# Zero matmuls and new batches in the last attention, gated weights made earlier, a scan in four parts

## The edit

In the last attention the 16 heads are dealt to banks and batches by a table. The two lone batches of one head (before: heads 0-2, 3, 4-6, 7, 8-10, 11, 12-14, 15) become two batches of four, and more scores of later heads ride beside them. The turned maxima move from bank 3 to a corner of bank 7. Matmuls of zeros are put in: in the idle lanes beside the first scores of heads 4 to 7, and between batches. Two stretches of `keep_warm` before the first scores are cut from 5 and 6 to 3 and 2 matmuls. The splitting of the maxima in two bf16 parts goes from VectorE to GpSimd, and the last `mT3` copy from ScalarE to VectorE. GpSimd makes both gated MLP weights, their biases and the scan's decay during the second attention instead of between the norms, and its residual sums wait until the `xn` tiles are written. The scan runs in parts of 256, 256, 256 and 128 columns, each started as its input is there, with the output rotation of the first half between the third and the fourth.

```diff
@@ tensor engine @@
-            keep_warm(6, 5)
+            keep_warm(6, 3)
             l3_qkT(1)
-            keep_warm(0, 6)
+            keep_warm(0, 2)
...
+        ST3_HEADS = (1, 2, 3, 0, 5, 6, 7, 4, 9, 10, 11, 8, 13, 14, 15, 12)
+        ST3_BANK = (4, 5, 6, 4, 5, 6, 4, 5, 6, 4, 5, 0, 4, 5, 6, 1)
...
+            def zeros_beside(h):
+                for g in ((h + 2) % G3, (h + 3) % G3):
+                    rows = slice(LANE * g, LANE * g + LANE)
+                    for i in range(2):
+                        mm(bank(4 + g).rearrange("p (a q) -> p a q", q=P), zeros[rows, :],
+                           zeros[rows, :].unsqueeze(1).to_broadcast([LANE, 4, P]))
...
             l3_first(range(0, 4))
-            l3_first(range(4, 7))
+            keep_warm(4, 3)
+            keep_warm(5, 0)
+            keep_warm(6, 0)
+            claim(eng, 7, "os3", 2)
+            for h in range(4, 8):
+                l3_first((h,))
+                zeros_beside(h)
             eng.wait_ge(sem("consts3"), 3)
             l3_turn_max(0)
-            l3_keys((0, 1, 2), (7,))
-            l3_first((8, 9))
-            l3_keys((3,), (10,))
+            keep_warm(5, 2)
+            l3_keys((0, 1, 2), (8,))
+            zero_matmuls(7, 2)
             l3_turn_max(1)
-            l3_keys((4, 5, 6), (11,))
+            l3_keys((3,), (9, 10, 11))
+            eng.wait_ge(sem("mT3"), 2)
+            zero_matmuls(7, 3)
+            l3_keys((4, 5, 6), (12,))
             eng.wait_ge(sem("vv"), 2 * G)
             eng.wait_ge(sem("ones_v"), 4)
             l3_values(0)
-            l3_first((12, 13))
-            l3_keys((7,), (14,))
             l3_turn_max(2)
-            l3_keys((8, 9, 10), (15,))
+            l3_keys((7,), (13, 14, 15))
+            l3_keys((8, 9, 10, 11))
             l3_values(1)
-            l3_keys((11,))
             l3_turn_max(3)
-            l3_keys((12, 13, 14))
+            claim(eng, 2, "oT", G + 1)
+            zero_matmuls(2, 2)
+            l3_keys((12, 13, 14, 15))
             l3_values(2)
-            l3_keys((15,))
             l3_tokens(False)
             l3_values(3)
             l3_tokens(True)
@@ gpsimd @@
             tt(bres[:, 0, :], W("rout1"), gcols(0), ALU.mult).then_inc(sem("gated_b"), 1)
+            for n in range(2):
+                tt(wff2g[n][:, :, :], W(f"wff2_{n + 1}").rearrange("p (c f) -> p c f", c=4), gcols(1 + 2 * n, 4), ALU.mult)\
+                    .then_inc(sem("gated_w"), 1)
+                tt(bres[:, n + 1, :], W(f"rff2_{n + 1}"), gcols(1 + 2 * n), ALU.mult).then_inc(sem("gated_b"), 1)
+            ...                                     # decay, moved here from behind norm_factors(1)
             norm_pow(1)
-            tt(wff2g[0][:, :, :], ...
-            tt(bres[:, 1, :], ...
             eng.wait_ge(sem("gated_b"), 2)
+            eng.wait_ge(sem("xn"), NT * 2)
             residual(1, bres[:, 1, :])
             norm_factors(1)
...
             norm_pow(2)
-            tt(wff2g[1][:, :, :], ...
-            tt(bres[:, 2, :], ...
             norm_pow(3)
             eng.wait_ge(sem("gated_b"), 3)
+            eng.wait_ge(sem("xn"), NT * 4)
             residual(3, bres[:, 2, :])
             norm_pow(4)
             eng.wait_ge(sem("xr"), G * 3 + 1)
+            eng.wait_ge(sem("xn"), NT * 5)
             tt(Xb[:, 0, :], X[:, 0, :], W("rao"), ALU.add).then_inc(sem("xb"), 1)
+            for e in range(NG3):
+                ...
+                pool.tensor_copy(ms3[:, e, 0:P:LANE], nm3[:, hs]).then_inc(sem("ms3_high"), 1)
+                eng.wait_ge(sem("ms3_high"), e + 1)
+                tt(ms3[:, e, 1:P:LANE], nm3[:, hs], ms3[:, e, 0:P:LANE], ALU.subtract).then_inc(sem("ms3"), 1)
             norm_pow(5, 1)
@@ vector @@
             for b in range(G):
                 ...                                 # ua, ub, uw of half b
+                eng.wait_ge(sem("scan_in"), b + 1)
+                if b == 0:
+                    eng.wait_ge(sem("decay"), 2)
+                scan(b, half(b), xs[:, TG - 1:TG] if b else 0.0)
+            scan(2, half(0), xs[:, T - 1:T])
+            eng.wait_ge(sem("scan"), 3)
+            rotate_out(0)
+            scan(3, slice(TG, TG + P), xs[:, TG - 1:TG])
+            eng.wait_ge(sem("scan"), 4)
+            rotate_out(1)
-            dve.tensor_tensor_scan(xs0[:, P:T], step[:, P:T], uw[:, P:T], 0.0, ALU.mult, ALU.add).then_inc(sem("scan"), 1)
-            eng.wait_ge(sem("scan"), 1)
-            dve.tensor_tensor_scan(xs[:, :], step, uw[:, :], xs0[:, T - 1:T], ALU.mult, ALU.add).then_inc(sem("scan"), 1)
-            for b in range(G):
-                tt(xr[:, half(b)], xs[:, half(b)], eri[:, half(b)], ALU.mult).then_inc(sem("rotout"), 1)
...
             for h in range(H3):
                 l3_maximum(h)
-                if h % G3 == G3 - 1:
-                    l3_parts(h // G3)               # the copy and the subtraction that GpSimd now does
+            eng.wait_ge(sem("m3_tr"), NG3)
+            dve.tensor_copy(mt3[:, NG3 - 1, :], turned_max3()).then_inc(sem("mT3"), 1)
@@ scalar @@
-            for h in range(H3):
-                if h % G3 == 0:
-                    l3_mT(h // G3)
-                l3_exp(h)
+            ...                                     # l3_mT(0), exps 0-2, l3_mT(1), exps 3-6, l3_mT(2), exps 7-15
```

More of the change, by code:

```diff
@@ L180, in build_program @@
         early[1] = 0
-        ua, ub, uw, xs, xs0, xr = (carve(early, [P, T]) for n in range(6))
+        ua, ub, uw, xs, spare, xr = (carve(early, [P, T]) for n in range(6))
         after_scan = early[1]
@@ L251, in turned_max3 @@
         def turned_max3():
-            return bank(3)[:, 0:P // 2].bitcast(BF16)
-        def st_bank(h):
-            return 4 + h % 3
+            return bank(7)[:, 3 * P:3 * P + P // 2].bitcast(BF16)
+        ST3_HEADS = (1, 2, 3, 0, 5, 6, 7, 4, 9, 10, 11, 8, 13, 14, 15, 12)
+        ST3_BANK = (4, 5, 6, 4, 5, 6, 4, 5, 6, 4, 5, 0, 4, 5, 6, 1)
         Q3_BANK, K3_BANK = 5, (2, 3)
@@ L307, in keep_warm, with zero_matmuls @@
                     eng.wait_ge(sem(freed[k][0]), freed[k][1])
+                zero_matmuls(k, n)
+            def zero_matmuls(k, n):
                 for i in range(n):
@@ L684, in l3_scores @@
                     eng.wait_ge(sem("max3"), h - G3 + 1)
-                if h % G3 == G3 - 1 and h >= G3:
-                    eng.wait_ge(sem("mT3"), h // G3)
             def l3_score(h, kt=None):
@@ L695, in l3_turn_max, with l3_keys @@
                 pe.transpose(turned_max3(), ms3[:, e, :], identb[:, :]).then_inc(sem("m3_tr"), 1)
-            def l3_keys(heads, beside=()):
-                for h in heads:
-                    claim(eng, st_bank(h), "exp3", h + 1)
+            def l3_keys(places, beside=()):
+                for n in places:
+                    claim(eng, ST3_BANK[n], "exp3", n + 1)
                 for h in beside:
                     l3_scores(h)
-                for h in heads:
-                    eng.wait_ge(sem("mT3"), h // G3 + 1)
-                    mm(bank(st_bank(h)).rearrange("p (k q) -> p k q", q=P), onesb[lane(h), :],
+                eng.wait_ge(sem("mT3"), places[0] // G3 + 1)
+                for n in places:
+                    h = ST3_HEADS[n]
+                    mm(bank(ST3_BANK[n]).rearrange("p (k q) -> p k q", q=P), onesb[lane(h), :],
                        mt3[lane(h), h // G3, :].unsqueeze(1).to_broadcast([LANE, NT, P]), True, False)
                 for kt in range(NT):
-                    for h in heads:
-                        last = mm(bank(st_bank(h))[:, tile_cols(kt)], kT3[lane(h), tile_cols(kt)], qm3[lane(h), h // G3, :],
+                    for n in places:
+                        h = ST3_HEADS[n]
+                        last = mm(bank(ST3_BANK[n])[:, tile_cols(kt)], kT3[lane(h), tile_cols(kt)], qm3[lane(h), h // G3, :],
                                   False, kt == NT - 1)
@@ L718, in l3_values @@
             def l3_values(e):
-                if e == 0:
-                    claim(eng, 7, "os3", 2)
                 if e == NG3 - 1:
@@ L725, in l3_values @@
                 for kt in range(NT):
-                    for g in range(G3):
-                        h = e * G3 + g
-                        last = mm(bank(7)[PAD * g:PAD * g + PAD, tile_cols(e)], v3[:, kt, h, :], p3[:, h % NP3, kt, :],
+                    for n in range(e * G3, (e + 1) * G3):
+                        h = ST3_HEADS[n]
+                        g = h % G3
+                        last = mm(bank(7)[PAD * g:PAD * g + PAD, tile_cols(e)], v3[:, kt, h, :], p3[:, n % NP3, kt, :],
                                   kt == 0, kt == NT - 1)
@@ L771, in _ @@
             keep_warm(7, 3)
-            claim(eng, 3, "oT", G + 1)
             eng.wait_ge(sem("otok3"), 2)
-            pe.transpose(bank(3)[:, 0:P], o3[:, :, :].rearrange("p h d -> p (h d)"), ident)\
+            pe.transpose(bank(2)[:, 0:P], o3[:, :, :].rearrange("p h d -> p (h d)"), ident)\
                 .then_inc(sem("oT_mm"), 1)
```

(70 more changed lines are left out.)

## The program it belongs to

```python
# x: (2, 512, 128); cond: (2, 128). Four layers, one after the other.
# layer 0: graph attention over the first 20 tokens, two directions
# layer 1: adaptive-norm block: windowed attention (8 heads), gated; MLP 128->512->128, gated
h = rmsnorm(x) * scale1 * (1 + sc) + sh
x = x + gate_a * (window_attention(h) @ W_out + b_out)
x = x + gate_m * (gelu(h2 @ W_ff1 + b_ff1) @ W_ff2 + b_ff2)
# layer 2: state-space block: h = Lam_bar * h_prev + B_bar u over all 512 tokens; MLP, gated
xs = scan(lambda s, u: Lam_bar * s + u, Bu)            # complex, 32 states
x = x + gate_s * (2 * Re(xs @ C) + D_diag * u)
x = x + gate_m2 * (gelu(ln(x) ... @ W1 + b1) @ W2 + b2)
# layer 3: attention with 16 heads of 8, all 512 keys, then a SwiGLU MLP
q, k, v = rope(...), rope(...), ...
attn = softmax(q @ k.T / sqrt(8))
x = x + (attn @ v) @ w_ao + b_ao
a, g = split(rmsnorm(x) @ w_fc + b_fc); x = x + (a * silu(g)) @ w_fo + b_fo
```

## The kernel as it stood

| | |
|---|---|
| time, two runs | 148.3 and 152.93 us (median 150.61) |
| time of the profiled execution | 146.77 us, its span 144.6 us |
| span of cores 0 to 7 | 144.6, 141.7, 141.8, 141.8, 142.1, 141.9, 144.5, 143.9 us |
| granted TensorE clock of cores 0 to 7 | 0.965, 0.987, 0.988, 0.988, 0.987, 0.988, 0.976, 0.964 |
| busy: PE, DVE, ACT, POOL | 127.2, 94.2, 61.2, 36.3 us |
| last attention on core 0: first scores start | 105.85 us |
| the second half of `kT` copied, its `qm` made | 104.66 + 0.37 us, 103.76 + 0.68 us |
| turns of the maxima 0, 1, 2, 3 on core 0 start | 110.14, 116.14, 122.38, 126.95 us |
| PE idle for the first half of the scan's output | 1.08 us, ends 83.73 us |
| PE idle for `xn`, second half, three norms | 1.30 us at 65.44, 1.12 us at 77.39, 0.90 us at 90.56 |

### Profiler output for the unedited kernel

How to read it: one execution, slowest core, us unless ns; L and a number is a source line. 1 busy time by engine, 2 the same in 40 slices (tenths; PEclk the granted TensorE clock), 3 DMA queues, 4 the chain that set the end, 5 groups by cost and what they waited for, 6 DMA issues and landing times.

```text
span 144.6 us, 2671 instructions; the slowest of 8 cores (141.7 to 144.6 us)
## 1 busy us (share of the span) xinstructions
PE 127.2 (88%) x984; PEld 89.9 (62%) x984; DVE 94.2 (65%) x253; ACT 61.2 (42%) x127; POOL 36.3 (25%) x67
## 2 busy tenths in 40 slices
PE   7999998999997998978986886999978979878893
PEld 2267887995653575837943543896625867766462
DVE  0498899959889995679966977147839434603322
ACT  4256048286657675647121004802250425547130
POOL 1053268330175900169043015013000000000110
PEclk9999999999999999999999999999998557999999
DMA  3999999100000000000000000000000000000000
GB/s 112 210 265 335 289 317 324 69 0 0 7 0 0 0 0 5 0 2 0 0 2 0 5 0 0 0 0 0 5 0 0 0 5 0 5 0 0 0 5 18
DMA packets 2536, 7.15 MB, mean 49 GB/s; under 512 B 236, under 2 KB 1500, under 8 KB 2268
## 3 DMA queue, kind: packets, MB, share of 16 engines
q1 hardware_dynamic: 2380, 6.72, 15.6%
q10 hardware_dynamic: 144, 0.27, 0.5%
HBM read 6.92 MB, written 0.07 MB: 48 GB/s over the span
## 4 chain that ended last, share of the span: by engine, by line
PE 34%; issue 33%; DVE 24%; POOL 4%; ACT 3%; POOLq 0%; DVEq 0%
PE pp L302 29%; DVE early L1135 3%; POOL rstd L990 3%; DVE xn L1141 3%; DVE window L1135 2%; DVE col L1135 2%; PE pp L561 1%; DVE bsum L1135 1%; PE pp L474 1%; DVE X L1135 1%; ACT early L889 1%; DVE st L1358 1%; PE pp L378 1%; DVE early L1498 1%; DVE mx L1444 1%
## 5 line engine op out<-in xcount | busy, mean ns | idle before, releaser
L990 POOL TENSOR_TENSOR rstd<-var,mhalf 128x2 f32<-128x2 f32 (+1 forms) x11 | 7.5, 683 | 76.6 <-DVE var L1141 76.5
L302 PE MATMUL pp<-zeros 128*128 128x512 bf16 x82 | 22.4, 403 | 1.5 <-POOL zeros L992 1.0
L805 ACT ACTIVATE hT<-pp,shf,scl 128x256 f32<-128x256 f32 (+1 forms) x11 | 6.1, 554 | 28.4 <-PE pp L474 28.4
L1543 DVE TENSOR_REDUCE nm<-pp 128x1 f32<-128x512 f32 x16 | 10.3, 686 | 9.7 <-PE pp L302 9.7
L970 ACT ACTIVATE window<-pp 128x512 f32<-128x512 f32 x16 | 8.7, 598 | 12.3 <-PE pp L302 12.3
L302 PEld LDWEIGHTS pp<-zeros 128*128 128x128 bf16 x82 | 8.2, 103 | 9.1 <-issue 2.3
L302 PE MATMUL pp<-kT,early 32*128 32x128 f32 (+1 forms) x62 | 12.8, 494 | 0.9 <-DVE nm L1543 0.9
L302 PEld LDWEIGHTS pp<-early,kT 32*128 32x128 f32 x128 | 11.1, 247 | 0.1
L302 PE MATMUL pp<-early,kT 32*128 32x128 f32 x128 | 11.1, 333 | 0.0
L302 PEld LDWEIGHTS pp<-kT,early 32*128 32x128 f32 x62 | 9.0, 246 | 3.0 <-DVE nm L1543 2.3
L302 PE MATMUL pp<-hT,w_sb 128*128 128x256 f32 (+1 forms) x48 | 9.9, 353 | 0.0
(11 more groups left out here) (228 smaller groups left out, 269.5 us busy)
## 6 DMA issues: line engine op xcount, KB each, us to landing
wm_sb<-wm SPq DMA_DIRECT2D x1, 1290.0 KB, 10.3
w_sb<-w SPq DMA_DIRECT2D x1, 1078.5 KB, 17.6
rw_sb<-rows SPq DMA_DIRECT2D x1, 832.0 KB, 13.0
w_sb<-w SPq DMA_DIRECT2D x1, 790.5 KB, 14.5
early<-adj SPq DMA_DIRECT2D x2, 384.0 KB
w_sb<-w SPq DMA_DIRECT2D x1, 706.0 KB, 18.7
w_sb<-w SPq DMA_DIRECT2D x1, 311.0 KB, 6.0
xT<-xt ACTq DMA_DIRECT2D x1, 266.0 KB, 4.5
```

The costliest lines, as they stand in the source:

```text
L302: return pe.matmul(o, l, r, start=start, stop=stop)
L805: return act.activation(o, i, ACT.Identity, bias=bias, scale=scale)
L990: return pool.tensor_tensor(o, a, b, op)
L1543: dve.tensor_reduce(nm3[:, h:h + 1], bank(h % G3), X_AXIS, ALU.max, negate=True).then_inc(sem("max3"), 1)
```

## On the chip

New time over old: 0.9279, so faster.

The changed kernel takes 135.69 us, median of 11 runs (135.38 to 137.46). Its ratio to the kernel before is 0.9279, 95% interval 0.9238 to 0.932, so it is faster by 7.2%. By that ratio the runs of before that it is compared with stand at 135.69 / 0.9279 = 146.2 us (executions in which the cores of one die ran slower are left out on both sides; the plain median of 10 runs of before was 148.33 us). The profiled execution took 135.73 us, its span 133.9 us against 144.6.

A forecast was written before the change was run, and what follows sets the result against it. The prediction took the kernel as a serial chain of short stages and added each stage's gain: 3.0, 0.9, 0.7, 2.5 and 1.0, together 8.1 us. From 146.8 to 148.3 this gave about 139.5 us, range 137.0 to 143.5.

The forecast's parts named there:

- the clock in the last attention: Last attention: zeros keep the granted clock up for most of the low stretch; the slowest core gains about 2.5 us.
- The step that failed for the clock: Last attention: turn to turn takes 6.0 and 6.2 us at low clock, 4.6 at full, so low clock costs 3.1 us.
- The step that failed for the batches: Last attention: two lone batches of about 1.2 us go, extra zeros cost about as much as one; gain 1.0 us.
- Norms: Three norms: with GpSimd's work moved away, second `xn` pairs shrink from 1.69 to about 0.6 us; gain 3.0 in all.
- Scan: Scan in four parts: 512 columns, 1.3 us, between last input and first rotation instead of 2.2; gain 0.9 us.
- Start of the attention: Before the last attention: scores start at 105.85 us, their inputs are there at about 105.05; gain 0.7 us.
- The strongest way to the other side: Last attention: zeros provoke an earlier, longer low clock, eating 6 us, maxima's way the rest; about 148 us; slower 0.02.
- The longer way of the maxima over GpSimd: Last attention: the maxima's longer way eats the rest of the gain, beside 6 us lost to a longer low clock.

## Looking back

### Why the direction was right and the forecast gain too small

The prediction was 139.5 us with a range of 137.0 to 143.5, counted from 146.8 to 148.3 us for the kernel before. The direction held; the time, 135.69 us, lay 1.3 us below the range. Of the 3.8 us to the forecast, 1.4 are the start, which stands at 146.2 us by the ratio, and 2.4 the gain: 10.5 us (146.2 to 135.7), where the terms summed to 8.1. Every gain that was named was there. The clock's was set too low, and the cost put on the zeros did not exist.

**Main cause of the outcome: the clock in the last attention, 3.75 us, forecast at 2.5.** Before, the granted clock there dropped to half (1.2 of 2.4 GHz) on every core, for 2 x (1 - 0.988) x 141.8 = 3.4 us on the best and 2 x (1 - 0.964) x 143.9 = 10.4 us on the worst. It fell 4 to 10 us behind the first scores, of which TensorE makes the later ones only as fast as VectorE takes their maxima. The zero matmuls end that. With the new batches and no zeros the kernel took 140.99 us, and in its profiled execution seven of eight cores had a mean clock of 0.949 to 0.987; with the zeros it took 135.69 us and all eight had 1.000. That is 5.3 us for zeros alone. In the old order of batches the zeros also brought every clock to 1.000: the stretch from the first scores to the last product with the values took 22.63 to 22.67 us on all cores, where without them the two cores that kept the clock took as long and the slowest took 28.06. In the profile of before the slowest core took 26.39, so the low clock cost it 26.39 - 22.64 = 3.75 us.

**The step that failed for the clock: its price was read as 3.1 us, with 4.6 us for each step from turn to turn at full clock.** Only the later steps take 4.6. The first one, which took 6.00 us at the low clock, takes 3.94 at the full one, as the old attention shows on a core that kept the clock (and 3.99 on core 6 of before itself, whose clock fell later). So the two steps cost 2.06 + 1.68 = 3.74 us. From 3.1 the prediction then took off 0.6 for a low clock that might remain. Of the 88 cores in the eleven executions of the changed kernel one had 0.987, all others 1.000.

The Trainium skill, page "TensorE: Matmul & The Clock Gate", section "What's actually happening", says that the throttled state is the default and that activity releases it, with 1.2 and 2.4 GHz as the two rates. The traces agree, in that stretches show 0.50 or 1.00 or a mean across a change, and adding work that computes nothing brought it to 1.00.

**The step that failed for the batches: "extra zeros cost about as much as one" lone batch, leaving 1.0 us.** The zeros cost nothing. Without them a core at full clock took 20.74 us from the first scores to the last product with the values, with them all cores take 20.52 to 20.54; in the old order it was 22.64 us without and 22.63 to 22.67 with them. They delay the second turn of the maxima by 0.45 us (7.12 us behind the first scores against 6.67), but not the third (11.75 against 11.86). The new batches' own gain is therefore 22.64 - 20.54 = 2.1 us, near the 2 x 1.2 us of the two lone batches before anything was taken off. Of it 1.6 us come between the first and the second turn and 1.0 behind the last, less 0.5 ahead of the first. The new order came with the moved bank of the turned maxima, the splitting of the maxima on GpSimd and the last copy on VectorE; no run parts these from the dealing of the heads.

**Norms: right.** Forecast 3.0 us in three places; the traces show 1.41, 1.09 and 0.70, 3.2 in all. With GpSimd's work put back between the norms, the pairs of writes took 1.69, 1.69 and 1.41 us again, and the way from the second attention to the first scores of the last one was 3.3 us longer on every core (44.95 against 41.65 us). The Trainium skill, page "GPSIMD Engine Reference", section "1. Specifications", says that GpSimd shares its SBUF interfaces with VectorE and contends with VectorE instructions in a 2-port mode or with two SBUF inputs. The trace agrees that the two contend: one-input writes from SBUF to SBUF take 1.69 us a pair beside GpSimd and 0.60 alone. In which mode they run it does not show. VectorE's maxima read from PSUM in the second attention took 1.23 us with the moved work beside them, and 1.21 to 1.23 before, so the new place is free.

**Scan: right in kind, 0.74 us for 0.9.** The path was to be 512 columns in 1.3 us. It took 1.54 for two parts of 256, since a part of 256 columns takes 0.69 to 0.75 us where 512 in one instruction took 1.28. The parts have a fixed cost that the count by columns left out.

**Start of the attention: forecast 0.7 us, 1.0 by the traces.** With the two keep-warm stretches back at their old length the scores began 1.0 us later and the cores' median span rose by 1.15 us. The shorter first stretch also lets the second turn of the keys, and so the copy of `kT`, come some 0.3 us sooner; the prediction held that copy fixed (and from 105.05 to 105.85 us it is 0.8, not 0.7).

**The strongest way to the other side**, zeros that provoke a longer low clock, did not come. The longer way of the maxima over GpSimd did not show either: the first turn came 0.50 us later relative to the first scores, but GpSimd had its input ready at 105.45 us and the turn started at 106.06, behind the score of one more head that TensorE now makes ahead of it.

The sum by the measured parts: norms 3.2, scan 0.74, start 1.0, batches 2.1 and clock 3.75, less 0.36 ahead of all this and with 0.27 behind it, give the 10.7 us between the two profiled spans. The parts of the attention are measured in other kernels than these two, so the sum is a check of them. The 5.3 us that the zeros are worth in the new order are more than 3.75, because there the low clock lasted longer (12 us on the slowest core).

### What to carry to other kernels

When a stage of TensorE waits for another engine in short steps, look at the granted clock of that stage on every core, and put full-width zero matmuls into the waits; here they cost nothing there, and a core that keeps the clock shows what they can give. Price a stage at full clock from such a core, step by step, and not from a later step of the same core. Zeros that delay ready work cost most of their length: six fewer ahead of the scores, 1.3 us of zeros, gave 1.0 us. Work of GpSimd that may be made at any time went without cost beside VectorE instructions that read from PSUM (1.23 us with it, 1.21 to 1.23 without), and not beside its SBUF-to-SBUF writes on the path (1.69 us against 0.60).

### What was not expected of the hardware

- Cores that run the same program in the same launch kept or lost the clock differently: without zeros one of eight had 1.000 and one 0.949, with spans of 133.4 and 138.7 us. The slowest core sets the time, so the clock cost is that of the worst core.
- TensorE was by no means idle ahead of the fall. Without the zeros, in the stretch from 103 to 105 us, TensorE of the slowest core was busy 1.93 of 2 us by the profile, and the clock fell in the next. A busy share taken from the profile, whose ends of matmuls are modelled, did not foretell it.
- Zeros in 32-row lanes beside real 32-row matmuls had no effect on time or clock while the full-width ones stood: 135.71 us without them, 135.69 with them. Alone they were not tried.
- VectorE's operations on one or two columns are also stretched beside GpSimd. In the changed kernel, beside the delayed residual sum, a pair of one-column scalings takes 0.77 us where it took 0.35 before, and a two-column copy 0.66 for 0.17. They delay nothing on the path here:

```profile
86.95 0.77 DVE L1164 TENSOR_TENSOR scl<-modq,wm_sb 128x1 f32<-128x1 f32 x2
87.76 0.66 DVE L1358 COPY shf<-modd 128x2 f32<-128x2 f32 x1
```
